# A decoder's wide attention and its last experts written as one program, by halves of the tokens

### What does this kernel compute?

```python
x = x + softmax(scale * (norm(x) w_q) (ctx w_k)^T) (ctx w_v) w_out + b_out   # 16 heads of 64, 6404 keys
xn = layernorm(x)
score = xn Wg + bg                        # 8 experts, the best two kept
gate = softmax over the two best scores
y = sum over e of  (silu(g_e xn W1[e]) * (g_e xn W3[e])) W2[e]   # g_e scales the expert's input
out = x + xn + y
```

### Which lines change?

The experts' work becomes a class, `Network`, whose pieces handle one half of the tokens, and the attention's program calls them. The first half's norm, gate scores, gates and first scaled input are put at fixed steps of the attention's last unit, which belongs to the second half. Behind the loop the experts run over the first half, then over the second; between the first half's experts stand the second half's closing attention work, norm and gates. The experts' weights are loaded during the last unit but one, into space that the keys of the last pair but one and two query buffers held. In the last unit VectorE adds every other step, the closing work of the unit before comes earlier, and hidden values use the space of the exponentials. The output bias is added by GpSimd at the attention's start, the gate's bias by VectorE, and the output is stored by halves from the same program.

```diff
-def attend_wide_heads(nc, name, PS, ident, ctxT, xn, xnT, x, O, A, ones_row, values):
+class Network:
...
+    def center(self, dve, h):
+        t, x = self.t, self.rows(h)
...
+            dve.wait_ge(self.xn_turned, h)
+        self.step(dve, dve.tensor_reduce(t["mean"], x, AX, ALU.add))
+        self.step(dve, dve.tensor_scalar(t["mean"], t["mean"], 1.0 / D, None, ALU.mult))
+        self.step(dve, dve.tensor_tensor(t["xn"], x, t["mean"].unsqueeze(2).to_broadcast(full), ALU.subtract))
+        self.step(dve, dve.tensor_tensor(t["square"], t["xn"], t["xn"], ALU.mult))
+        self.step(dve, dve.tensor_reduce(t["var"], t["square"], AX, ALU.add))
+        dve.tensor_scalar(t["var"], t["var"], 1.0 / D, EPS, ALU.mult, ALU.add).then_inc(self.var_ready, 1)
+    def normalize(self, dve, h):
+        t, x = self.t, self.rows(h)
+        dve.wait_ge(self.rstd_ready, h + 1)
+        dve.tensor_tensor(t["xn"], t["xn"], t["rstd"].unsqueeze(2).to_broadcast([P, TT // 2, D]),
+                          ALU.mult).then_inc(self.xn_ready, 1)
+        if self.second:
...
+    def choose(self, dve, h):
...
+        dve.wait_ge(self.sc_filled, h + 1)
+        scores = self.PS[:, self.banks["glue"], 0:TT // 2 * EXPERTS].rearrange("p (t e) -> p t e", e=EXPERTS)
...
+    def gate(self, dve, h):
+        t, step = self.t, self.step
+        dve.wait_ge(self.e2_ready, h + 1)
...
+    def scale_input(self, dve, h, e):
+        i = self.item(h, e)
+        dve.wait_ge(self.gates_spread, i + 1)
+        if i >= 2:
+            dve.wait_ge(self.h_filled, (i - 1) * FC)
...
+    def weigh_hidden(self, dve, h, e, c):
+        i = self.item(h, e)
+        n = i * FC + c
+        dve.wait_ge(self.a_done, n + 1)
+        if i >= 2 and c == 0:
+            dve.wait_ge(self.y_done, i - 1)
+        to, a = self.t["hid"][:, i % 2, c, :], self.t["act_a"][:, n % 4, :]
+        dve.tensor_tensor(to, a, self.bank(("hid", 2 + n % 2)), ALU.mult).then_inc(self.h_done, 1)
...
+    def turn_tokens(self, pe, h):
+        pe.wait_ge(self.xn_ready, h + 1)
+        for t in range(TT // 2):
+            i = pe.transpose(self.bank("glue")[:, t * P:(t + 1) * P], self.t["xn"][:, t, :], self.ident[:, :])
+        i.then_inc(self.xn_turned, 1)
...
+    def score(self, pe, h):
+        pe.wait_ge(self.xnT_ready, h + 1)
+        pe.wait_ge(self.loaded, 32)
+        for t in range(TT // 2):
+            at = h * HALF + t * P
+            i = pe.matmul(self.bank("glue")[:, t * EXPERTS:(t + 1) * EXPERTS], self.t["xnT"][:, at:at + P],
+                          self.t["wg"], start=True, stop=True)
+        i.then_inc(self.sc_filled, 1)
...
+    def spread_gates(self, pe, h, e):
+        i = self.item(h, e)
+        if e == 0:
+            pe.wait_ge(self.gates_copied, h + 1)
+        if i >= 1:
+            pe.wait_ge(self.xs_done, i)
+        pe.matmul(self.bank("spread"), self.t["spread"][:, e, :], self.t["gatesT"][h], start=True,
+                  stop=True).then_inc(self.gates_spread, 1)
+    def hidden(self, pe, h, e, c):
+        i = self.item(h, e)
+        n = i * FC + c
+        units = slice(c * P, (c + 1) * P)
+        if c == 0:
+            if h == 0:
+                pe.wait_ge(self.w_loaded[e], 48)
+            pe.wait_ge(self.xs_done, i + 1)
+        if n >= 2:
+            pe.wait_ge(self.h_done, n - 1)
+        xs = self.t["xsT"][:, i % 2, :]
+        pe.matmul(self.bank(("hid", n % 2)), self.t["w1"][:, e, units], xs, start=True, stop=True)
+        pe.matmul(self.bank(("hid", 2 + n % 2)), self.t["w3"][:, e, units], xs, start=True,
+                  stop=True).then_inc(self.h_filled, 1)
+    def output(self, pe, h, e):
+        i = self.item(h, e)
+        pe.wait_ge(self.h_done, (i + 1) * FC)
+        for c in range(FC):
+            ins = pe.matmul(self.bank(("out", h)), self.t["w2"][:, e, c, :], self.t["hid"][:, i % 2, c, :],
+                            start=(e == 0 and c == 0), stop=(e == EXPERTS - 1 and c == FC - 1))
+        ins.then_inc(self.y_done, 1)
...
+def wide_heads_and_experts(nc, name, net_name, PS, ident, ctxT, xn, xnT, x, O, A, values, out):
...
+    NET = {"center": 21, "root": 24, "normalize": 27, "turn": 31, "score": 33, "choose": 35, "exp": 37, "gate": 39,
+           "turn_gates": 43, "spread": 45, "scale": 47}
+    def slices(n):
+        return (11, 15, 19, 23) if n < LAST else (9, 11, 13, 15)
+    def scale_at(n):
+        return 25 if n < LAST else 17
+    def y_at(n):
+        return 30 if n < LAST else 20
+    SLICES = len(slices(0))
...
@@ -1098,7 +1344,7 @@
     def dve_adds(j):
-        return j % KT % 4 == 3 and 7 <= j % KT
+        return j % KT % (2 if j // KT == LAST else 4) == (1 if j // KT == LAST else 3) and 7 <= j % KT
...
+            "hid": prob[:, 2:6, :, :].rearrange("p (i a) b n -> p i (a b) n", i=2),
+        })
+        banks = {("hid", i): i for i in range(4)}
+        banks.update({("out", 0): 5, ("out", 1): 4, "spread": 6, "glue": 7})
+        net = Network(m, True, PS, banks, ident, x, tiles)
+        net_items = [(h, e) for h in range(HALVES) for e in range(EXPERTS)]
...
             pool.memset(ones_wide[:, :], 1.0).then_inc(ones_set, 1)
+            pool.wait_ge(bo_loaded, 16)
+            pool.tensor_tensor(x[:, :, :], x[:, :, :], bo.unsqueeze(1).to_broadcast([P, TT, D]),
+                               ALU.add).then_inc(bias_added, 1)
...
                 n, kt = j // KT, j % KT
-                if kt == SCALE_AT and n >= 1:
+                if n >= 1 and kt == scale_at(n):
                     scale_out(n - 1)
+                if n == LAST - 1 and kt == 8:
+                    pool.wait_ge(scored, n * KT)
+                    pool.wait_ge(side_filled, filled_count[("k", PAIRS - 1, KF - 1)])
+                    net.set_constants(pool)
+                if n == LAST and kt == NET["root"]:
+                    net.root(pool, 0)
                 if kt == 0 or dve_adds(j):
                     continue
...
             scale_out(UNITS - 1)
+            net.root(pool, 1)
...
                     if f == 5 and n % HALVES == 1 and 1 < p < PAIRS:
                         load_in(p)
+                    if n == LAST - 1 and f == 1:
+                        sp.wait_ge(scored, n * KT)
+                        sp.dma_start(tiles["wg"], A[net_name + "_wg"]).then_inc(net.loaded, 16)
+                        sp.dma_start(tiles["bias_g"], A[net_name + "_bg"]).then_inc(net.loaded, 16)
+                    if n == LAST - 1 and 1 <= f <= EXPERTS:
+                        load_expert(f - 1)
...
                         load_out(p - 1)
-            sp.wait_ge(side_filled, filled_count[("t", UNITS - 1)])
-            sp.dma_start(bo, A["x1_bo"]).then_inc(bo_loaded, 16)
+            for h in range(HALVES):
+                sp.wait_ge(net.out_added, h + 1)
+                sp.dma_start(out.rearrange("o (t p) d -> p (o t) d", p=P)[:, h * TT // 2:(h + 1) * TT // 2, :],
+                             net.rows(h)).then_inc(stored, 16)
+            sp.wait_ge(stored, 16 * HALVES)
...
+                    if j % KT == NET["turn"]:
+                        pe.wait_ge(dve_freed, dve_count[("y", LAST - 1)])
+                        pe.wait_ge(negated, negated_count[("s", LAST - 1)])
+                        net.turn_tokens(pe, 0)
+                    if j % KT == NET["score"]:
+                        net.score(pe, 0)
+                    if j % KT == NET["turn_gates"]:
+                        net.turn_gates(pe, 0)
+                    if j % KT == NET["spread"]:
+                        net.spread_gates(pe, 0, 0)
             weigh(STEPS - 2)
             weigh(STEPS - 1)
-            for item in last_items:
-                side(item)
-            pe.wait_ge(bo_loaded, 16)
-            for t in range(TT):
-                i = pe.matmul(PS[:, t // 4, (t % 4) * P:(t % 4 + 1) * P], ones_row, bo, start=True, stop=True)
-            i.then_inc(bias_summed, 1)
+            for i, (h, e) in enumerate(net_items):
+                for c in range(FC):
+                    net.hidden(pe, h, e, c)
+                    if i == 7 and c == 0:
+                        net.turn_gates(pe, 1)
+                    if i + 1 < len(net_items) and c == (3 if i == 7 else 1):
+                        net.spread_gates(pe, *net_items[i + 1])
+                if i == 0:
+                    side(("s", LAST))
+                if i == 2:
+                    side(("y", LAST))
+                if i == 4:
+                    net.turn_tokens(pe, 1)
+                if i == EXPERTS + 1:
+                    pe.wait_ge(out_copied, UNITS)
+                if i >= 1:
+                    net.output(pe, *net_items[i - 1])
+                if i == 4:
+                    net.score(pe, 1)
+                if i == 9:
+                    net.turn_output(pe, 0)
+            net.output(pe, HALVES - 1, EXPERTS - 1)
+            net.turn_output(pe, 1)
...
+            act.wait_ge(pv_done, STEPS - 4)
+            act.wait_ge(dve_summed, sum_count[STEPS - 6])
```

(160 more changed lines are left out.)

111 lines of the change are left out of this document (104 added, 7 removed).

### Where does the old version spend its time?

How to read it: one execution, slowest core, us unless ns; L and a number is a source line. 1 busy time by engine, 2 the same in 40 slices (tenths; PEclk the granted TensorE clock), 3 DMA queues, 4 the chain that set the end, 5 groups by cost and what they waited for, 6 DMA issues and landing times. The chain is left out here.

```text
span 4140.2 us, 56904 instructions
## 1 busy us (share of the span) xinstructions
PE 3645.1 (88%) x21112; PEld 1501.8 (36%) x21112; DVE 2689.4 (65%) x4358; ACT 2142.4 (52%) x2531; POOL 2437.1 (59%) x1275
## 2 busy tenths in 40 slices
PE   5766888888888888968999999999999999999699
PEld 2231222222222243424444444444444444444343
DVE  5538888888888223666666666666666676674232
ACT  3447888888888722544444444444444444444221
POOL 4113565656565100505787888888888888889700
PEclk7777999999999978868999999999999999999889
DMA  2013001011000010510000000010100100011100
GB/s 73 24 54 67 1 1 33 1 17 17 1 1 1 1 44 6 221 49 16 27 28 29 27 28 27 28 29 27 29 27 28 29 28 29 26 30 32 65 9 6
DMA packets 74154, 126.07 MB, mean 30 GB/s; under 512 B 10509, under 2 KB 26459, under 8 KB 73211
## 3 DMA queue, kind: packets, MB, share of 16 engines
q1 hardware_dynamic: 73884, 122.43, 10.4%
HBM read 87.76 MB, written 34.64 MB: 30 GB/s over the span
## 5 line engine op out<-in xcount | busy, mean ns | idle before, releaser
L1192 POOL TENSOR_TENSOR att_total<-att_total,att_prob 128x1024 f32<-128x1024 f32 x608 | 1569.3, 2581 | 343.0 <-ACT att_prob L1418 289.3
L1418 ACT ACTIVATE att_prob<-PS 128x1024 f32<-128x1024 f32 x816 | 791.7, 1022 | 1007.7 <-PE PS L1325 1003.9
L1461 DVE TENSOR_REDUCE att_top_piece<-PS 128x1 f32<-128x512 f32 (+1 forms) x1586 | 988.1, 665 | 350.5 <-PE PS L1267 340.9
L725 DVE TENSOR_REDUCE att_top_piece<-PS 128x1 f32<-128x512 f32 (+1 forms) x1485 | 926.7, 664 | 143.5 <-PE PS L498 129.4
L652 ACT ACTIVATE att_prob<-PS 128x1024 f32<-128x1024 f32 (+2 forms) x912 | 864.2, 1004 | 179.9 <-PE PS L530 179.4
L1338 PE MATMUL PS<-att_prob,att_vals 128*64 128x512 f32 x3264 | 792.6, 605 | 3.7 <-issue 2.9
L498 PE MATMUL PS<-cross_Kstack,cross_Qmax 49*128 49x512 bf16 (+1 forms) x1664 | 324.4, 390 | 186.7 <-DVE att_top_piece L725 169.7
L552 PE MATMUL PS<-att_prob,cross_Vst 128*32 128x512 f32 x3264 | 443.8, 606 | 0.5 <-ACT att_prob L652 0.2
L1267 PE MATMUL PS<-att_k_hi,att_q_hi 64*128 64x512 f32 (+1 forms) x1664 | 382.1, 458 | 65.1 <-DVE att_top_piece L1461 64.3
L424 POOL TENSOR_TENSOR att_stage<-att_stage,att_run 128x512 f32<-128x512 f32 x150 | 191.5, 1277 | 416.9 <-ACT att_stage L631 416.9
L498 PEld LDWEIGHTS PS<-cross_Kstack,cross_Qmax 49*128 49x128 bf16 x1664 | 93.6, 94 | 686.5 <-DVE att_top_piece L725 507.8
(11 more groups left out here) (249 smaller groups left out, 3430.7 us busy)
## 6 DMA issues: line engine op xcount, KB each, us to landing
att_vals<-values SPq DMA_DIRECT2D x192, 256.0 KB, 2.6
values<-mla_stage SPq DMA_DIRECT2D x24, 1024.0 KB, 4.1
f_w<-in_f_w SPq DMA_DIRECT2D x40, 256.0 KB, 5.4
cross_Kstack<-kparts SPq DMA_DIRECT2D x36, 204.0 KB
kparts<-att_prob SPq DMA_DIRECT2D x42, 128.0 KB, 1.9
att_vals<-values SPq DMA_DIRECT2D x16, 192.0 KB, 2.3
k_ctxT<-in_ctxT SPq DMA_DIRECT2D x1, 2448.0 KB
cross_Kstack<-kparts SPq DMA_DIRECT2D x36, 64.0 KB
```

The lines of the kernel that those rows point to most:

```text
L725: dve.tensor_reduce(top_piece[:, n % 2, s * QT + qt, c:c + 1], PS[:, banks[item][s], 0:w], AX, ALU.max).then_inc(dve_freed, 1)
L1192: pool.tensor_tensor(so_far, so_far, prob[0:rows, j % RING, :, :], ALU.add).then_inc(summed, 1)
L1418: act.activation(prob[:, j % RING, :, :].rearrange("p a b -> p (a b)"), PSf[:, b:b + 2 * HALF], ACT.Exp, scale=scale).then_inc(exped, 1)
L1461: dve.tensor_reduce(top_piece[:, n % 2, s * QT + qt, c:c + 1], PS[:, bank_of(item, s), 0:w], AX, ALU.max).then_inc(dve_freed, 1)
```

### How fast was the old version?

| what | value |
| --- | --- |
| median of three runs | 4149.5 us |
| profiled execution: its time, span | 4141.97 us, 4140.2 us |
| TensorE busy | 3645.1 us (88%) |
| GpSimd busy | 2437.1 us (59%) |
| VectorE busy | 2689.4 us (65%) |
| ScalarE busy | 2142.4 us (52%) |
| TensorE busy from 3880 to 3900 us, granted clock | 8.08 of 20 us, 0.81 |
| TensorE busy from 3900 to 3920 us, granted clock | 7.73 of 20 us, 0.50 |
| TensorE busy from 4000 to 4020 us, granted clock | 20.00 of 20 us, 1.00 |

### What happened to the run time?

The kernel now needs 1.5% less time.

The changed kernel takes 4089.57 us (median of four runs, 4082.33 to 4092.13), against 4148.97 us for the kernel before (median of four, 4147.57 to 4153.58): 59.4 us less, a ratio of 0.9852 with a 95% interval of 0.9835 to 0.9869.

The account below looks back on a forecast made before the run. TensorE was taken to bound the kernel's end on both sides of a 62.0 us hole. Savings of 66 us less 13 us coming back gave 53 us, hence 4096 us, between 4084 and 4110.

Parts of the forecast that it names:

- The pause goes: Between the attention's last product and the first expert product: nearly all of TensorE's 62.0 us hole goes.
- The first products at full clock, about 2 us: First few expert products: the pause had lowered the granted clock, a pair taking 2.00 us, later ones 0.86; about 2 us saved.
- The prediction's way to a slower kernel: Expert stage: small waits keep TensorE's clock low over half of it, adding some 120 us, about 4216 us; slower's chance 0.03.
- The end, 2 us: After the last product with W2: of 8.3 us, half the tokens and no program entry save about 2 us.
- The last unit, 7 us longer: Attention's last unit: about 3 us of moved TensorE work, plus about 4 us waiting for GpSimd at earlier closing work.
- The experts, 3 us of moved products and 3 of delays: Between the experts: about 3 us of moved TensorE work, and about 3 us of delay from VectorE's norm and gates.

### Why was the prediction right, and which terms were mis-sized?

**The main cause.** The time fell mainly because the serial glue between the attention's last product and the first expert's product (GpSimd's last fold of the sums, reciprocals, scaling, projection, norm, scores, gates) now runs beside TensorE's large products, half of the tokens at a time: this is 39.9 of the 57.3 us gained from a common mark ahead of the last unit to the end. TensorE's pause there was 62.0 us, 38.2 of them waits and the rest small products at the lower clock, and is gone; from then on TensorE waits once, for 0.7 us, in 190 us. With the same program, halves and early weights, but all that glue in series ahead of the experts, the pause was 45.8 us again and the kernel took 4129.26 us and not 4089.57: by the stretch from the mark the 39.9 us were lost. With the first half's norm and gates alone put back into the pause, 19.9 us were lost, with the attention's closing work alone 11.0; the sum, 30.9 us, leaves by subtraction 9.0 for the second half's norm and gates, which no run put back alone.

**The 17.4 us that do not hang on overlap.** That series kernel was still faster than the kernel before. Its pause was 16.3 us shorter: GpSimd's last fold began 1.0 us after TensorE's last product and not 9.7 (8.6 us), which fits that VectorE takes every other add of the last unit: with its share put back to one in four the fold began 4.7 us behind, though TensorE had been held up by then; the bias products and the entry into the norm's program are gone (about 5 us, from the end of the projection's add at 3910.72 to the norm's start at 3915.88); and norm and gates of two halves in series took 32.6 us where the whole at once had taken 34.5. In those 34.5 lay 2.9 us of entry into the experts' program (the norm's last copy ends at 3927.01, the first score product starts at 3929.90) and eight small bias products of 0.52 us, both gone now, so halving by itself buys nothing. The last unit was 2.4 us shorter, the end 2.7, and the experts 4.0 us longer.

**The pause goes: right.** The prediction took all of the 62.0 us as gone, and the first expert product follows the last attention product at once.

**The first products at full clock, about 2 us: right.** Before, the granted clock was 0.50 from 3900 to 3950 us, the lower of the two levels, 1.2 GHz, while TensorE was busy for a part of the time only, and the first pair took 2.00 us against 0.86. In the changed kernel it is 1.00 there and the first pair takes 1.05 us in the chain. With a pause of 21.0 us put back the first pair took 2.04 us. The Trainium skill, "TensorE: Matmul & The Clock Gate", in "What's actually happening", says that the throttled state is the default and that activity releases it; the traces agree, with the granted clock of 0.50 and 1.00 on either side. The prediction's way to a slower kernel, small waits that hold the lower clock through the expert stage, found no ground: there were no such waits.

**The end, 2 us: right, 2.7.** From the last product to the end of the span it is 5.6 us and not 8.3.

**The last unit, 7 us longer: wrong in size, 0.8.** The prediction gave 3 us to the moved products and 4 to a wait of TensorE for GpSimd, whose closing work comes earlier. The products were sized well: the unit took 117.4 us with them and 114.2 without, 3.2 us. The wait was not there. The prediction worked with GpSimd's lag as it was and left out that the change also takes adds away from it: 31 adds and 17.0 us of idle time in a stretch of 118 us where there had been 40 and 5.9. Without the moved products the unit was even 2.4 us shorter than before, so that 0.8 remains; that the smaller share of GpSimd is the reason is likely, but shown by no run alone. With VectorE's share put back to one step in four, the unit took 123.5 us, 6.0 more. That lies 6.9 over the kernel before, close to the 7 predicted, but by luck: at the earlier closing work, where the 4 us were expected, TensorE waited for 1.3. Its larger new waits, 2.7 and 1.6 us, came from VectorE's small operations for the choice and the gates, eight of which had to sit out an add of GpSimd.

**The experts, 3 us of moved products and 3 of delays: nearly right in sum, wrong in kind.** With the 2 us of clock this was a net 4; the stage took 6.7 us longer (188.3 and not 181.6). VectorE's reciprocals, norm and gates between the experts delayed TensorE by nothing that the waits show. The moved products (sums, projection, turns, scores) cost 4.0 us. What was overlooked is the spreading of the gates over the partitions, which the halves do sixteen times singly and no longer eight times in pairs. TensorE's timeline of one expert for one half, in the changed kernel, and then, from the chain that ended last in the kernel before, the products with W2 that lie one expert apart:

```profile
3995.78 3.60 PE L1174 MATMUL PS<-att_prob,f_w 128*128 128x512 f32 x8
3999.21 1.02 PE L1166 MATMUL PS<-f_xsT,f_w 128*128 128x512 f32 x2
...
4001.79 1.02 PE L1167 MATMUL PS<-f_xsT,f_w 128*128 128x512 f32 x2
4002.74 1.12 PE L1152 MATMUL PS<-k_ctxT 8*128 8x512 f32 x2
4003.79 1.12 PE L1166 MATMUL PS<-f_xsT,f_w 128*128 128x512 f32 x2
4004.75 1.02 PE L1167 MATMUL PS<-f_xsT,f_w 128*128 128x512 f32 x2
...
4007.33 3.60 PE L1174 MATMUL PS<-att_prob,f_w 128*128 128x512 f32 x8
```

```profile
4048.53 3.63 PE PS L1638 x8
...
4071.24 3.63 PE PS L1638 x8
```

One half takes 11.55 us (3995.78 to 4007.33), two 23.10; an expert with both halves took 22.71 before (from the products with W2 at 4048.53 to those at 4071.24 us). Two starts that lie 0.86 us apart among equal products lie 0.95 apart ahead of the spread (8 rows of weights) and 0.96 behind it, and this is paid for each half. Eight times 0.39 is 3.1 us, and one spread of a half more stands in the stage than before (0.9). With the 1.8 us that the first products give back at the full clock, this comes to 6.2 of the 6.7 us; 0.5 stay open.

**The sum.** 62.0 + 2.7 - 0.8 - 6.7 is 57.2 us by the traces and 59.4 by the medians, where 53 was predicted. Of the 4 us between forecast and traces, 6 come from the last unit, where GpSimd's wait did not come, and 0.7 from the end; the experts gave 2.7 back.

### What carries over to other kernels?

When a profile shows one engine pausing between two stretches that keep it fully busy, list what the pause is made of and ask which half of it can run beside the end of the first stretch and which beside the start of the second; the split into halves is the means, and pays only with the overlap (39.9 of 57.3 us here, while the same halves in series took 32.6 us for what the whole, an entry of 2.9 us included, had done in 34.5). Before pricing a wait for a lagging engine, look whether the same change also takes work away from that engine: here the adds that VectorE took over from GpSimd in one unit were worth 6 us, most of it not at the wait that had been priced but because GpSimd's unbroken adds held up VectorE's small operations. And small products put singly between large ones cost more than the same products in pairs, here 0.39 us for each pair that was split.

### What was not expected of the hardware?

Some of VectorE's tiny operations on the gates, 0.16 to 0.19 us each otherwise, took over 2 us where they met an add of GpSimd, and ended with it. The changed kernel's timeline in the last unit:

```profile
3864.14 0.18 DVE L1086 TENSOR_SCALAR f_key<-f_hot 128x32 f32<-128x32 f32 x1
3864.32 2.39 POOL L1481 TENSOR_TENSOR att_total<-att_total,att_prob 128x1024 f32<-128x1024 f32 x1 [2.52 <-ACT att_prob L1755]
3864.35 2.40 DVE L1087 TENSOR_TENSOR f_sc<-f_sc,f_key 128x32 f32<-128x32 f32 x1
...
3872.10 2.67 POOL L1481 TENSOR_TENSOR att_total<-att_total,att_prob 128x1024 f32<-128x1024 f32 x1 [0.66 <-ACT att_prob L1755]
3872.45 2.35 DVE L1093 TENSOR_SCALAR f_g<-f_e 128x4 f32<-128x4 f32 x1
```

The operation of line 1087 ends 0.04 us after GpSimd's add, that of line 1093 0.03 us after. The Trainium skill, "SBUF — State Buffer", in "Who interferes with whom", calls the pair of ports that VectorE and GpSimd share an exclusive lock; these lines agree. In the changed kernel, where GpSimd pauses between its adds, it cost TensorE nothing that the waits show.

With VectorE's share of the adds put back to one step in four, GpSimd adds without a pause, and the same thing happens eight times, for 2.01 to 2.37 us each. Not every operation is held up. From the timelines of GpSimd and VectorE in that kernel:

```profile
3867.24 2.39 POOL L1481 TENSOR_TENSOR att_total<-att_total,att_prob 128x1024 f32<-128x1024 f32 x1
```

```profile
3867.41 0.19 DVE L1083 TENSOR_REDUCE f_kmax<-f_key 128x4 f32<-128x32 f32 x1
3867.63 2.04 DVE L1084 TENSOR_TENSOR f_hot<-f_order,f_kmax 128x32 f32<-128x32 f32 x1
```

The reduction of line 1083 runs through in 0.19 us in the middle of GpSimd's add; the operation of line 1084, which reads two tiles, ends 0.04 us after the add. From the first of these operations to the last, with one or two adds of VectorE's own among them, it is 23.9 us there and 13.1 in the changed kernel, and without such adds 4.6 with all glue in series, where GpSimd stands idle beside them. By its waits this cost TensorE 4.3 of the 5.6 us that it stood longer than in the changed kernel: 2.7 for exponentials, which stood on ScalarE behind the choice, and 1.6 for the gates.
